# Weight layout woven into the first group of a four-layer graph kernel

## The edit

The layout's steps become steps of the `FIRST` lists: `turn` (a weight's blocks turned), `gram`, `c2`, `bw` on TensorE, `turnhi`, `gramhi`, `hi_*` on ScalarE, `turnlo`, `gramlo`, `lo_*`, `scale`, `c2lo`, `bwlo` on VectorE, `rep` and `half` on GpSimd, `in_*` on SyncE. Each waits for what it needs alone. The turns come in another order (mask first, w2 last). SyncE loads adj and x of group 0 first; ScalarE's queue keeps three loads. The five bias vectors of columns are loaded as rows of 128 into one tile and turned by one transpose, where before five loads wrote columns element by element.

```diff
 FIRST_TEXT = {
     "pe": """
-        at.0+:5 at.1+:7 at.2+:6 at.3+:3 ax.0+:1 ax.1+:3 ax.2+:6 h0.0+:4 h0.1+:2 ax.3+:0 h0.2+:6 h0.3+:3
-        x1t.0+:1 amx.0+:5 x1t.1+:3 amx.1+:0 xg.0+:1 x1t.2+:7 amx.2+:6 xg.1+:2 x1t.3+:1 amx.3+:3 xg.2+:7
-        xg.3+:1 v1.0+:7 wt.0+:1 v1.1+:0 pb.0+:4 v1.2+:3 v1.3+:5 x2t.0+:6 x2t.1+:3 v2.0+:6 x2t.2+:3 mp.0+:7
-        x2t.3+:0 mp.1+:7 k1.0+:3 q0.0+:5 k0.0+:2 q1.0+:1
+        at.0+:2 at.1+:2 turn.0+:6 ax.0+:1 at.2+:6 turn.1+:4 at.3+:3 ax.1+:1 turn.2+:7 ax.2+:0 turn.3+:4
+        ax.3+:5 turn.4+:6 h0.0+:7 h0.1+:1 gram.0+:3 h0.2+:4 h0.3+:5 gram.1+:0 turn.5+:2 amx.0+:6 x1t.0+:4
+        turn.6+:1 turn.7+:5 x1t.1+:2 amx.1+:7 xg.0+:3 x1t.2+:0 amx.2+:6 xg.1+:2 x1t.3+:3 amx.3+:4 xg.2+:0
+        xg.3+:2 turn.8+:3 turn.9+:0 turn.10+:4 turn.11+:2 wt.0+:6 v1.0+:5 turn.12+:3 v1.1+:7 pb.0+:1
+        turn.13+:4 turn.14+:2 v1.2+:6 mp.0+:1 turn.15+:3 v1.3+:7 turn.16+:1 turn.17+:5 mp.1+:0 x2t.0+:6
+        turn.18+:7 c2.0+:0 x2t.1+:6 turn.19+:3 x2t.2+:2 v2.0+:4 x2t.3+:1 bw.0+:3 q1.0+:2 k1.0+:3 k0.0+:0
+        q0.0+:7
     """,
...
     "sp": """
-        lh.0+ lh.1+ lh.2+ lh.3+
+        la.0+ in_mask.0+ la.1+ lx.0+ la.2+ in_b0.0+ la.3+ lx.1+ lx.2+ lx.3+ lh.0+ in_vec.0+ in_v.0+ lh.1+
+        lh.2+ in_q.0+ in_k.0+ in_bias.0+ in_o.0+ lh.3+ in_w2.0+ in_w1.0+
     """,
...
-        TURNS = [("w2", (w2T_raw[:, r, :],), turned("w2", C2, C)(r)) for r in range(C2)]
+        TURNS = [("mask", (maskT[:, :],), [raw_mask])]
...
+        TURNS.append(("vec", (cols[:, :],), [vec_rows[0:3 * C + 2 * C2, :]]))
...
-        ACT_LOADS = [("qk1", "L1_gnn_Wqk"), ("w1", "L3_gnn_W1"), ("k", "L2_gnn_Wk"), ("w0", "L0_gnn_W"), ("wv1", "L1_gnn_Wv")]
...
-        VECTORS += [(t[:, :], ins[n].rearrange("(c p) -> p c", p=P))
-                    for t, n in ((bq_col, "L2_gnn_bq"), (bk_col, "L2_gnn_bk"), (bv_col, "L2_gnn_bv"),
-                                 (gamma_col, "L3_gnn_gamma"), (beta_col, "L3_gnn_beta"))]
...
+        ACT_LOADS = [("qk1", "L1_gnn_Wqk"), ("w0", "L0_gnn_W"), ("wv1", "L1_gnn_Wv")]
...
+            def vec_in(q, g):
+                for n, at, m in ROWS:
+                    sp.dma_start(vec_rows[at:at + m, :], ins[n].rearrange("(c p) -> c p", p=P)).then_inc(weight_loaded["vec"], 16)
...
+            def turn(a, n, o):
+                load, _, blocks = TURNS[n]
+                load = LOADED_WITH.get(load, load)
+                pe.wait_ge(weight_loaded[load], 16 * PARTS_OF.get(load, 1))
+                for k, blk in enumerate(blocks):
+                    m = pe.transpose(o[:, k * P:k * P + blk.shape[0]], blk, ident[0:blk.shape[0], 0:blk.shape[0]])
+                return m
...
             pe.wait_ge(set_ident, 2)
-            for n, (load, _, blocks) in enumerate(TURNS):
-                pe.wait_ge(weight_loaded[load], 16)
-                if n >= 8:
-                    pe.wait_ge(set_read, n - 7)
-                for k, blk in enumerate(blocks):
-                    m = pe.transpose(ps[:, n % 8, k * P:(k + 1) * P], blk, ident[:, :])
-                m.then_inc(set_made, 1)
-            pe.wait_ge(set_read, NT)
...
-            pe.wait_ge(set_read, NT + 4)
-
             walk(FIRST["pe"], -1, ())
+            pe.wait_ge(read["turn"], NT)
+            pe.wait_ge(split_made, len(SPLITS))
             walk(ORDER["pe"], 0, FIRST["pe"])
```

More of the change, by code:

```diff
@@ L93 @@
-        ln0_norm.2+ amx.1+ x1t.2+ ln0_norm.3+ x1t.3+ amx.2+ amx.3+ wexp.0+ ln1_norm.0+ x2t.0+ ln1_norm.1+
-        ln1_norm.2+ x2t.1+ ln1_norm.3+ x2t.2+ x2t.3+ mp.0+ v2.0+ mp.1+ k1.0+ k0.0+ q0.0+ q1.0+
+        at.0+ ax.0+ at.1+ at.2+ at.3+ hi_w0.0+ ax.1+ hi_wv1.0+ ax.2+ hbc.0+ ax.3+ gramhi.0+ ln0_norm.0+
+        gramhi.1+ ln0_norm.1+ x1t.0+ x1t.1+ ln0_norm.2+ amx.0+ x1t.2+ ln0_norm.3+ amx.1+ amx.2+ x1t.3+
+        turnhi.0+ turnhi.1+ amx.3+ turnhi.2+ turnhi.3+ turnhi.4+ turnhi.5+ wexp.0+ turnhi.6+ mp.0+
@@ L95 @@
+        ln1_norm.0+ hi_wo.0+ turnhi.7+ mp.1+ x2t.0+ ln1_norm.1+ ln1_norm.2+ x2t.1+ ln1_norm.3+ x2t.2+ x2t.3+
+        v2.0+ hi_w2.0+ k1.0+ q1.0+ k0.0+ q0.0+
     """,
     "dve": """
[L97 to L100, removed]
@@ L101 @@
-        ln1_aggr.3+ x2t_lo.0+ x2t_lo.1+ x2t_lo.2+ x2t_lo.3+
+        turnlo.0+ ax_lo.0+ asum.0+ turnlo.1+ turnlo.2+ lo_w0.0+ turnlo.3+ ax_lo.1+ turnlo.4+ h0.0+ ax_lo.2+
+        ln0_stats.0+ h0.1+ ln0_aggr.0+ ax_lo.3+ ln0_stats.1+ ln0_aggr.1+ h0.2+ gramlo.0+ ln0_stats.2+ h0.3+
+        ln0_aggr.2+ turnlo.5+ ln0_stats.3+ gramlo.1+ x1t_lo.0+ ln0_aggr.3+ ecnt.0+ x1t_lo.1+ xg.0+ lo_wv1.0+
+        x1t_lo.2+ xg.1+ x1t_lo.3+ turnlo.6+ turnlo.7+ xg.2+ xg.3+ turnlo.8+ turnlo.9+ wmax.0+ turnlo.10+
+        turnlo.11+ wnorm.0+ turnlo.12+ pcol.0+ v1.0+ ln1_stats.0+ ln1_aggr.0+ v1.1+ ln1_stats.1+ v1.2+
@@ L102 @@
+        ln1_aggr.1+ turnlo.13+ ln1_stats.2+ v1.3+ ln1_aggr.2+ ln1_stats.3+ turnlo.14+ ln1_aggr.3+ x2t_lo.0+
+        turnlo.15+ turnlo.16+ turnlo.17+ turnlo.18+ turnlo.19+ x2t_lo.1+ x2t_lo.2+ x2t_lo.3+ c2lo.0+
+        lo_wo.0+ bwlo.0+ scale.0+ scale.1+ scale.2+ scale.3+ lo_w2.0+
     """,
     "pool": """
-        mask.0+ xb.0+ xb.1+ am.0+ xb.2+ xb.3+ ln0_root.0+ ln0_root.1+ ln0_root.2+ ln0_root.3+ hT.0+ wm.0+
-        hb.0+ ln1_root.0+ ln1_root.1+ ln1_root.2+ ln1_root.3+ x2c.0+ x2c.1+
+        mask.0+ xb.0+ xb.1+ xb.2+ am.0+ xb.3+ hT.0+ ln0_root.0+ ln0_root.1+ ln0_root.2+ ln0_root.3+ hb.0+
@@ L224, in build @@
             ("b0_all", D), ("c2_all", D), ("b2_all", D), ("bw_all", D), ("b1_all", D2)))
-        bq_col, bk_col, maskT = sb("bq_col", C), sb("bk_col", C), sb("maskT", B)
+        vec_rows, cols, maskT = sb("vec_rows", P), sb("cols", 3 * C + 2 * C2), sb("maskT", B)
+        bq_col, bk_col, bv_col = (cols[:, k * C:(k + 1) * C] for k in range(3))
+        gamma_col, beta_col = (cols[:, 3 * C + k * C2:3 * C + (k + 1) * C2] for k in range(2))
         minus_half, eps_col, eps4_col = sb("minus_half", 1), sb("eps_col", 1), sb("eps4_col", 1)
@@ L254, in build @@
         nm = {n: sb(f"{n}_nm", G) for n in LNS}
-        made = {s: sem(f"{s}_made") for s in BANKS}
+        layout = ("turn", "gram", "c2", "bw")
+        made = {s: sem(f"{s}_made") for s in BANKS if s not in layout}
+        made["turn"] = made["gram"] = made["c2"] = made["bw"] = sem("layout_made")
         read = {s: sem(f"{s}_read") for s in BANKS}
-        hi_made = {s: sem(f"{s}_hi") for s in SPLIT}
+        hi_made = {s: sem(f"{s}_hi") for s in SPLIT if s not in layout}
         x_loaded, a_loaded = ([sem(f"{n}_loaded{g}") for g in range(G)] for n in ("x", "a"))
@@ L276, in build @@
         out_stored = [sem(f"out_stored{g}") for g in range(G)]
[L278 to L281, removed]
+        weight_loaded = {n: sem(f"{n}_loaded") for n in ("w2", "qk1", "ow1", "qkv", "mask", "w0", "wv1", "vec", "b0", "bias")}
+        set_ident, scaled, rep_made, split_hi, split_made = (sem(n) for n in (
+            "set_ident", "scaled", "rep_made", "split_hi", "split_made"))
+        made_order = [(s, g) for s, g, _, _ in FIRST["pe"] if s in layout]
+        hi_order = [(s, g) for s, g, _, _ in FIRST["act"] if s in ("turnhi", "gramhi") or s.startswith("hi_")]
+        rep_order = [(s, g) for s, g, _, _ in FIRST["pool"] if s in ("rep", "half")]
+        lo_order = [s[3:] for s, _, _, _ in FIRST["dve"] if s.startswith("lo_")]
         def borrow(buffer, start, *shape):
@@ L330, in build @@
             TURNS.append(("qk1", (wk1T[:, r, :],), turned("qk1", C, C)(C + r)))
+        TURNS.append(("vec", (cols[:, :],), [vec_rows[0:3 * C + 2 * C2, :]]))
+        for n, t, c in (("v", wvT, C), ("q", wqT, C), ("k", wkT, C)):
+            for r in range(C):
+                TURNS.append((n, (t[:, HI, r, :], t[:, LO, r, :]), turned(n, C, c)(r)))
         for r in range(C):
             TURNS.append(("o", (woT_full[:, r, :],), turned("o", C, C)(r)))
-        for n, t, c in (("w1", w1T, C2), ("q", wqT, C), ("k", wkT, C), ("v", wvT, C)):
-            for r in range(C):
-                TURNS.append((n, (t[:, HI, r, :], t[:, LO, r, :]), turned(n, C, c)(r)))
@@ L336, in build @@
-        TURNS.append(("mask", (maskT[:, :],), [raw_mask]))
+        for r in range(C):
+            TURNS.append(("w1", (w1T[:, HI, r, :], w1T[:, LO, r, :]), turned("w1", C, C2)(r)))
+        for r in range(C2):
+            TURNS.append(("w2", (w2T_raw[:, r, :],), turned("w2", C2, C)(r)))
         NT = len(TURNS)
+        last_turn = {n: k for k, (n, _, _) in enumerate(TURNS)}
+        halves = [n for n, (_, dst, _) in enumerate(TURNS) if len(dst) == 2]
+        SPLITS = {"w0": (raw["w0"], w0), "wv1": (raw["wv1"], wv1), "wo": (woT_full, woT), "w2": (w2T_full, w2T)}
@@ L351, in build, with repeated @@
+        LOADED_WITH = {"q": "qkv", "k": "qkv", "v": "qkv", "o": "ow1", "w1": "ow1"}
+        PARTS_OF = {"qkv": 3, "ow1": 2, "vec": 5, "bias": 3}
+        BIASES = ((bo_all, "L2_gnn_bo"), (b2_all, "L3_gnn_b2"), (b1_all, "L3_gnn_b1"))
+        ROWS = (("L2_gnn_bq", 0, C), ("L2_gnn_bk", C, C), ("L2_gnn_bv", 2 * C, C),
+                ("L3_gnn_gamma", 3 * C, C2), ("L3_gnn_beta", 3 * C + C2, C2))
```

(169 more changed lines are left out.)

15 lines of the change are left out of this document (5 added, 10 removed), and 2 rows, old and new, of the table BANKS.

## The computation

```python
h  = adj @ (x @ W0 + b0) / adj.sum(-1)                     # layer 0
q, k = split(x @ Wqk); w = mask * (q . (adj @ (k * mask))) / 16
L  = softmax(w, over nodes) * (x @ Wv)                      # layer 1
q, k, v = x @ Wq.T + bq, x @ Wk.T + bk, x @ Wv.T + bv       # layer 2, 8 heads
ctx = softmax(q k.T * 32**-0.5 * 2 * adj) v;  ctx @ Wo.T + bo
h  = layer_norm(relu(hyper(x, adj, W1, b1))) * gamma + beta # layer 3
y  = hyper(h, adj, W2, b2) + x
# hyper(x, adj, W, b) = D^-1 H B^-1 H.T (x @ W.T) + b, H = (adj != 0)
```

## The kernel as it stood

| | before |
|---|---|
| time, median of 3 runs | 1855.54 us (1854.58 to 1856.67) |
| the profiled execution: time, span | 1856.53 us, 1854.8 us |
| TensorE busy | 1809.7 us (98%) |
| VectorE, ScalarE, GpSimd busy | 1446.6, 1444.9, 1439.4 us (78% each) |
| mean granted TensorE clock | 0.992 |
| chain that ended last, TensorE's share | 94% |

### Its profile

The page is one execution under the profiler, slowest core; times in us unless marked ns, Lnnn a source line. Parts: engine busy times, 40 slices in busy tenths (PEclk is TensorE's granted clock), DMA queues, the critical chain, the costliest instruction groups (busy, mean ns, idle before and its releaser), DMA issues.

```text
span 1854.8 us, 52832 instructions
## 1 busy us (share of the span) xinstructions
PE 1809.7 (98%) x15357; PEld 1589.4 (86%) x15357; DVE 1446.6 (78%) x3909; ACT 1444.9 (78%) x4463; POOL 1439.4 (78%) x2857
## 2 busy tenths in 40 slices
PE   6999999999999999999999999999999999999997
PEld 5788888888888888888888888888888888888886
DVE  5687787877787877887877877877878777878775
ACT  3777788877788877888877888777888777888776
POOL 3677887777887778887778877778877778877775
PEclk8899999999999999999999999999999999999998
DMA  4011001111011111011110011110011110111100
GB/s 130 7 41 41 17 23 40 40 40 40 6 34 40 40 40 35 5 40 40 40 40 27 12 40 40 40 40 16 24 40 40 40 40 5 35 40 40 37 20 12
DMA packets 95434, 62.94 MB, mean 34 GB/s; under 512 B 10288, under 2 KB 94768, under 8 KB 95408
## 3 DMA queue, kind: packets, MB, share of 16 engines
q1 hardware_dynamic: 93648, 60.73, 11.2%
q10 hardware_dynamic: 1760, 1.90, 0.3%
HBM read 45.82 MB, written 16.78 MB: 34 GB/s over the span
## 4 chain that ended last, share of the span: by engine, by line
PE 94%; DVE 2%; issue 1%; POOL 1%; ACT 1%; SPq 0%; DMA 0%; DVEq 0%; POOLq 0%
PE ps L437 55%; PE ps L540 6%; PE ps L508 6%; PE ps L500 5%; PE ps L516 4%; PE ps L422 4%; PE ps L453 3%; PE ps L529 3%; PE ps L490 2%; PE ps L474 2%; PE ps L447 2%; DVE z L975 1%; PE ps L427 1%; SPq L390 0%; DMA x<-in_L_gnn_Wq_dram 0%
## 5 line engine op out<-in xcount | busy, mean ns | idle before, releaser
L673 ACT ACTIVATE z<-z,z_max 128x128 f32<-128x128 f32 x1024 | 399.1, 400 | 0.1
L763 POOL TENSOR_TENSOR ln_rs<-ln_ve,minus_half 128x1 f32<-128x1 f32 x640 | 351.8, 550 | 50.2
L783 POOL TENSOR_TENSOR z<-z,z_rcp 128x1024 f32<-128x1024 f32 x128 | 242.9, 1898 | 39.6 <-DVE z_rcp L993 39.6
L766 POOL TENSOR_SCALAR ln_nm<-ln_mv,ln_rs 128x1 f32<-128x1 f32 x640 | 169.3, 265 | 109.8 <-POOL ln_rs L763 109.8
L612 ACT ACTIVATE h<-h,ln_nm,ln_rs 128x512 f32<-128x512 f32 x128 | 104.5, 816 | 155.7 <-POOL ln_nm L766 154.3
L761 POOL TENSOR_TENSOR ln_ve<-ln_mv,eps_col 128x1 f32<-128x1 f32 x640 | 121.5, 190 | 116.6 <-DVE ln_mv L899 116.4
L437 PE MATMUL ps<-w1T,txT 128*128 128x512 f32 x768 | 210.1, 409 | 1.0 <-DVE txT L909 0.9
L975 DVE SCALAR_TENSOR_TENSOR z<-ps,a_hold 128x512 f32<-128x512 f32 x256 | 174.2, 681 | 41.5 <-PE ps L500 33.1
L437 PE MATMUL ps<-w2T,mnT 128*128 128x256 f32 x1536 | 206.0, 283 | 0.0
L673 ACT ACTIVATION_READ_ACCUMULATOR z<-z,z_max 128x1 f32 x1024 | 202.9, 198 | 0.0
L437 PEld LDWEIGHTS ps<-w2T,mnT 128*128 128x128 f32 x1536 | 192.5, 188 | 10.0 <-issue 2.0
(11 more groups left out here) (152 smaller groups left out, 5024.0 us busy)
## 6 DMA issues: line engine op xcount, KB each, us to landing
x_in<-in_x_dram SPq DMA_DIRECT2D x128, 128.0 KB, 2.2
a_hold<-in_adj_dram SPq DMA_DIRECT2D x128, 128.0 KB, 2.3
out_dram<-y_out SPq DMA_DIRECT2D x128, 128.0 KB, 1.9
a_in<-in_adj_dram SPq DMA_DIRECT2D x128, 64.0 KB, 1.9
x<-in_L_gnn_Wqk_dram ACTq DMA_DIRECT2D x1, 512.0 KB, 5.7
h<-in_L_gnn_W_dram SPq DMA_DIRECT2D x1, 512.0 KB, 5.0
h<-in_L_gnn_W_dram ACTq DMA_DIRECT2D x1, 512.0 KB, 9.4
v<-in_L_gnn_Wo_dram SPq DMA_DIRECT2D x1, 256.0 KB, 6.3
```

Of the source, the lines that this page charges most:

```text
L673: m = act.activation(z[:, g % 2, h, :], z[:, g % 2, h, :], ACT.Exp, bias=z_max[:, g % 2, h:h + 1], accum_out=z_sum[:, g % 2, h:h + 1])
L763: pool.tensor_tensor(rs[n][:, g:g + 1], ve[n][:, g:g + 1], minus_half[:, :], ALU.pow).then_inc(root_made[n], 1)
L766: pool.tensor_scalar(nm[n][:, g:g + 1], mv[n][:, g, 0:1], rs[n][:, g:g + 1], -1.0, ALU.mult, ALU.mult).then_inc(shift_made[n], 1)
L783: pool.tensor_tensor(zg, zg, z_rcp[:, g % 2, :].unsqueeze(2).to_broadcast([P, HEADS, P]), ALU.mult)\
```

## Timing with the edit

New time over old: 0.9894, so faster.

| | before | after |
|---|---|---|
| time, median | 1855.26 us (4 runs, 1854.58 to 1856.67) | 1836.25 us (4 runs, 1835.81 to 1836.38) |
| ratio | | 0.9894, 95% interval 0.9879 to 0.9910 |
| the profiled execution's span | 1854.8 us | 1834.7 us |
| TensorE busy | 1809.7 us | 1802.5 us |
| mean granted TensorE clock | 0.992 | 0.998 |

The kernel is 19.0 us faster by the medians, 20.1 us by the spans. The last line of the table is the one to read. The loop's order is the same in both kernels, so the start of its first transpose says what the change did ahead of it: it comes 20.7 us sooner, and the span follows to within 0.6 us.

What follows compares the result with a forecast made beforehand. TensorE was taken to bound the kernel from the first group's end on. The terms 8.0 (idle) + 2.5 (filled gaps) + 2.5 (clock) - 0.5 (new waits) = 12.5 us saved gave 1843.0 us, range 1837 to 1849.

Steps and rivals of the forecast that it cites:

- TensorE sets the end, and the change acts only ahead of the loop's order: Whole kernel: TensorE bounds it from the first group's end on; only the serial stretch ahead changes, loop work stays unchanged.
- Idle time ahead of the first group: Before the first group's first transpose at 28.73 us: about 4 of TensorE's 12 idle us remain, 8.0 us go.
- the 12.0 us that the forecast counted before: TensorE's waits before the first group: 6.3 us first matrix and stall, 4.8 us Wq, 0.9 us VectorE.
- the start was forecast at 4 us: With adjacency and x loaded first, TensorE begins near 4 us, estimated from small loads taking 2.2 to 2.9 us.
- Woven turns fill the gaps of the first group: Inside the first group, layout turns fill some 2.5 us of TensorE's 2.8 us idle time.
- new waits: First group: waits for w0 after the larger L1 matrix and behind VectorE's layout work, about 0.5 us net lost.
- the one window that I read: First group, 45 to 50 us: TensorE busy only 2.20 of 5 us during VectorE's softmax and normalization chain.
- I expect most of the cost of the two slow projections, about 2.5 us, to come back: First group, clock at 0.52 for 10 us: six projection passes take 2.91 against 1.55 us; denser TensorE regains about 2.5 us.
- The way to the other side: First group: some 15 us of VectorE copies stretch the chain over 12 us, clock stays low, near 1860 us; slower 0.02.

## Afterwards

### Why the prediction was wrong

The direction held, with room: forecast was a time 12.5 us less, and the medians moved by 19.0 us. The measured 1836.25 us lies 0.75 us below the range's low end of 1837 us. The main cause of the measured outcome is that TensorE, which does the layout and the first group one after the other before, with gaps and two stretches at half clock, now does both as one dense stretch that begins as soon as the inputs are there. It reaches the loop's order at 42.18 us, where it was 62.88 us: 12.5 us of that are idle time (19.1 us down to 6.65), 8.2 us are the rate at which it ran (43.76 us busy down to 35.53, with as many recorded matmuls), most of it the two stretches at half clock.

- **TensorE sets the end, and the change acts only ahead of the loop's order: right.** The loop's order starts 20.7 us sooner, the span is 20.1 us shorter. With the layout woven but the loads in their old order it was 8.45 us and 8.2 us; with the inputs loaded first but the layout left ahead of the group, the loop's order started at 63.00 us against 62.88, at a ratio of 0.9994 (0.9984 to 1.0003).
- **Idle time ahead of the first group, forecast 8.0 us less: near.** It was 12.9 us (28.73 less 15.84 busy) and is 5.9 us of waiting for adj and x at the start, so 7.0 us went. Two misses partly cancelled: the 12.0 us that the forecast counted before left out the last wait of 0.85 us, for VectorE's `bw_all` at 28.73 us, and the start was forecast at 4 us, where the first transpose is at 3.03 us but the second adjacency landed only at 5.92.
- **Woven turns fill the gaps of the first group, forecast 2.5 less 0.5 us for new waits, 2.0 net: too small.** The first group had 6.2 us idle (34.15 less 27.92 busy), not the 2.8 us of the one window that I read, and nearly all were filled: behind the inputs' wait 0.8 us is left. The new waits did not come. TensorE waited for no weight at all, not for w0 either, and VectorE's layout copies stretched nothing that TensorE felt. That is 5.5 us in place of 2.0.
- **"I expect most of the cost of the two slow projections, about 2.5 us, to come back": this is the step that failed most.** The term counted two projections of one low stretch. There were two stretches of about 10 us at the lower clock, 15.3 to 25.5 us in the layout and 49.4 to 59.6 us in the first group, and everything in them ran at half rate. TensorE was busy for 7.37 and 8.51 us in them, so their cost comes to half of that, an estimate of 7.9 us; the whole change measured 8.2 us. The rows read for the forecast had both: 8.79 us busy at a granted clock of 0.52 in the first group, and products of the layout at 654 ns each, which took 1.99 us for eight in place of 3.78 where the clock stayed up. Keeping TensorE busy in the old order with transposes of no use took 3.5 us off the layout's busy time and 4.0 us off the first group's (and 1.1 us more went ahead of the first of them). In that order the kernel's time fell by only 4.95 us (ratio 0.9976), as TensorE then waited longer for others. In the woven order the traces show no such waits, which is why I count all 8.2 us.
- Sum: 7.0 + 5.5 + 8.2 = 20.7 us, where 8.0 + 2.0 + 2.5 = 12.5 us had been forecast.
- **The way to the other side,** a chain stretched by some 15 us of VectorE's copies and a clock that stays low: neither came. VectorE is busy for 30.3 of the 36.26 dense us, and TensorE waits for it 0.2 us in all.

The order of the loads and the weaving are not two gains that add. Loads first, with the layout still ahead of the group, gave nothing; weaving with the old loads gave 0.9957 (0.9940 to 0.9974); together they gave 0.9894. The dense stretch takes the same time in both woven kernels (36.26 and 35.66 us), and the loads set when it begins: 5.92 or 18.77 us. The third part, vectors as rows, has no gain that these runs can show: with columns put back the kernel took 1837.61 us, at a ratio of 0.9896. Its loop's order started 0.6 us later, but all of that came from first matmuls that ran at half rate for longer; from there on both kernels took 29.8 us to the loop's order.

In every trace TensorE's first matmuls ran at half rate: eight transposes took 1.94 us at the start of the layout, where 1.07 us is their time later. After a wait of 4.85 us eight transposes took 1.97 us; with transposes of no use in the first part of that wait and 2.62 us of it left idle, they took 1.09 us. On the clock, the Trainium skill's "TensorE: Matmul & The Clock Gate" (Part 1: The HAM clock gate) says that "the default state is throttled, and activity releases the throttle". The traces agree.

Open stays what a low clock would cost inside the woven order; that it would cost its full size is argued from the missing waits and wasn't tried. Nor was the 0.6 us between the gain at the loop's start and that of the span followed; it is less than the 2.1 us by which runs of the kernel before differ.

### What to carry to other kernels

Where a setup and a first iteration stand one behind the other ahead of a loop that one engine bounds, judge a change by when that engine begins the loop, and split what is ahead of it into idle time and busy time over the whole stretch, not from one window. Idle time of TensorE can cost twice, once itself and again in a stretch at half clock behind it, so sum the busy time of all slow stretches before sizing what filling the gaps may give. When the gaps are filled with other work of the same kernel, load first what the earliest of that work reads: each half alone brought the loop's start forward by 0 and 8 us here, both together by 20.7.

### What the runs showed of the hardware

- The record of the granted clock did not show the slow rate of the first work. With the inputs' loads put first and nothing else changed, TensorE stood idle until 12.88 us and the record says 1.00 all along, yet eight transposes took 1.94, 1.91 and 1.90 us, close to the 1.97 us at a recorded 0.50 in the kernel before, and from 18.88 us on 1.07 us. After the change too, four matmuls of one form took 1.22 us at 7.00 us and 0.61 us at 11.41 us, at a recorded 1.00. Durations of one form tell the rate there.
- How long that first slow stretch lasted differed between traces. With the same transposes in the same order, four of them took 1.06 us at 9.34 us in the kernel before and 0.62 us at 9.73 us in the kernel before with filling transposes, ahead of the first of these.
- In the layout the recorded clock fell at 15.3 us, within an idle stretch of 4.85 us; with 20 transposes of no use ahead of the same load the idle stretch there was 2.62 us, and the clock did not fall.
- The fall in the first group came after idle stretches of 0.71 and 2.14 us (up to 45.18 and 49.08 us), and the clock stayed low for some 10 us although TensorE was fully busy from 55 us on.
- The hold of 3.49 us at one column load before is not the price of such a load: in the woven kernel the same loads took 0.47 to 0.51 us each to issue, and with only the inputs moved ahead in the kernel before the last of them took 1.88 us. The column loads do make many small packets, 1859 more under 512 B in the whole kernel for vectors of 1792 elements, but no cost of theirs was measured here. The Trainium skill's "DMA: Bandwidth & Descriptors" (Rules for kernel authors) says that a non-contiguous last dimension goes down to a descriptor for each element. The packet counts agree.
